# Attention rounds: the subtraction of the row maxima moved to GpSimd, and the values spread by GpSimd and ScalarE together

### What is the reference?

```python
def _diff_attn(x, Wq, Wk, Wv, lq1, lq2, lk1, lk2, Wo, bo):   # B, N, DM, H = 8, 512, 256, 16;  D = 8
    q = (x @ Wq.T).reshape(b, n, H, D, 2).transpose(0, 1, 4, 2, 3).reshape(b, n, 2 * H, D) * D ** (-0.5)
    k = (x @ Wk.T).reshape(b, n, H, D, 2).transpose(0, 1, 4, 2, 3).reshape(b, n, 2 * H, D)
    v = (x @ Wv.T).reshape(b, n, H, 2 * D).transpose(0, 2, 1, 3)
    att = jnp.einsum('bnqd,bnkd->bnqk', q, k)
    att = jnp.nan_to_num(att)
    att = jax.nn.softmax(att.astype(jnp.float32), axis=-1)
    lam = jnp.exp(jnp.sum(lq1 * lk1)) - jnp.exp(jnp.sum(lq2 * lk2)) + LAMBDA_INIT
    att6 = att.reshape(b, n, 2, H, 2, H)
    att2 = att6[:, :, 0, :, 0, :] - lam * att6[:, :, 1, :, 1, :]
    out = jnp.einsum('bnah,bhnd->bnad', att2, v)
    out = _rmsnorm(out) * (1.0 - LAMBDA_INIT)
    return out.reshape(b, n, d) @ Wo.T + bo
```

### Which lines change?

VectorE no longer subtracts the row maxima. GpSimd does (below_top), with the sign turned: maximum minus score. ScalarE bounds that at zero with a Relu and takes the exponential with scale -1. The values' spreading is split: GpSimd fills groups 4 to 7 of Vbd, and ScalarE groups 0 to 3, one activation for each group, scaled by the mask's column. The scaling of the queries, which was a ScalarE activation in every round, moves into the copies that empty PSUM before the rounds. T becomes triple and mx double, VectorE's order in a round changes, and combine and weigh come one round later.

```diff
--- before.py
+++ after.py
@@ -952,7 +952,7 @@
...
-    AREA = TH * DM
+    AREA, BY_ACT = TH * DM, 4
@@ -978,11 +978,10 @@
...
-    Qs = c.sb("Qs", [P, 2, G8, NH], ctx=own)
...
-    T = c.sb("T", [P, 2, 4 * G8, NH], ctx=own)
+    T = c.sb("T", [P, 3, 4 * G8, NH], ctx=own)
...
-    mx = c.sb("mx", [P, 4 * G8], ctx=own)
+    mx = c.sb("mx", [P, 2, 4 * G8], ctx=own)
@@ -1009,8 +1008,10 @@
...
+    bounded = sem("bounded")
...
+    vbd_rest = sem("vbd_rest")
@@ -1034,13 +1035,13 @@
...
-        def empty(n, copy):
+        def empty(n, copy, scaled=None):
...
             if n < V0:
...
-                return copy(q[:, :, 4 * j:4 * j + 4].rearrange("p g n -> p n g"),
-                            bank.rearrange("p (n g) -> p n g", n=4))
+                return (scaled if q is QT else copy)(q[:, :, 4 * j:4 * j + 4].rearrange("p g n -> p n g"),
+                                                     bank.rearrange("p (n g) -> p n g", n=4))
             if n < VT0:
@@ -1101,31 +1102,40 @@
...
-            def normalize(i, s):
+            def below_top(i):
...
+                pool.wait_ge(mx_ready, upto(i))
+                pool.tensor_tensor(T[:, i % 3], mx[:, i % 2].unsqueeze(2).broadcast_to([P, 4 * G8, NH]), T[:, i % 3],
+                                   ALU.subtract).then_inc(t_ready, 1)
...
+            def normalize(i):
...
                 if i >= 2:
...
-                pool.tensor_tensor(PN[:, s].rearrange("p k n a -> p n k a"), T[:, s].rearrange("p n (k a) -> p n k a", k=2),
-                                   Z[:, s].unsqueeze(2).unsqueeze(3).broadcast_to([P, 4 * G8, 2, H_]),
+                pool.tensor_tensor(PN[:, i % 2].rearrange("p k n a -> p n k a"),
+                                   T[:, i % 3].rearrange("p n (k a) -> p n k a", k=2),
+                                   Z[:, i % 2].unsqueeze(2).unsqueeze(3).broadcast_to([P, 4 * G8, 2, H_]),
...
             def spread_v(i, s):
                 if i >= 2:
...
-                pool.tensor_tensor(Vbd[:, s].rearrange("p t (G d) -> p t G d", d=DV),
-                                   VT[:, i, :, :].unsqueeze(2).broadcast_to([P, TH, G8, DV]),
-                                   c.maskV[:].unsqueeze(1).unsqueeze(3).broadcast_to([P, TH, G8, DV]),
-                                   ALU.mult).then_inc(vbd_ready, 1)
+                pool.tensor_tensor(Vbd[:, s].rearrange("p t (G d) -> p t G d", d=DV)[:, :, BY_ACT:, :],
+                                   VT[:, i, :, :].unsqueeze(2).broadcast_to([P, TH, G8 - BY_ACT, DV]),
+                                   c.maskV[:, BY_ACT:].unsqueeze(1).unsqueeze(3).broadcast_to([P, TH, G8 - BY_ACT, DV]),
+                                   ALU.mult).then_inc(vbd_rest, 1)
...
-            for i in range(GB):
-                normalize(i, i % 2)
-                if 2 <= i + 1 < GB:
-                    pool.wait_ge(t_ready, upto(i + 1))
-                    spread_v(i + 1, (i + 1) % 2)
+            for i in range(GB + 1):
+                if i < GB:
+                    below_top(i)
+                if i:
+                    normalize(i - 1)
+                if 2 <= i < GB:
+                    spread_v(i, i % 2)
...
         def _(act):
@@ -1139,6 +1149,9 @@
             def copy(out, in_):
...
+            def scaled(out, in_):
+                return act.activation(out, in_, ACT.Copy, scale=float(D_ ** -0.5))
@@ -1149,19 +1162,22 @@
...
                 if by_act[n]:
...
-                    empty(n, copy).then_inc(empty_a, 1)
...
-            def take_q(i, s):
+                    empty(n, copy, scaled).then_inc(empty_a, 1)
...
+            def exponent(i):
+                act.wait_ge(t_ready, upto(i))
+                act.activation(T[:, i % 3], T[:, i % 3], ACT.Relu).then_inc(bounded, 1)
+                act.wait_ge(bounded, upto(i))
+                act.activation(T[:, i % 3], T[:, i % 3], ACT.Exp, scale=-1.0).then_inc(e_ready, 1)
...
+            def spread_v(i, s):
...
                 if i >= 2:
-                    act.wait_ge(s_ready, upto(i - 2))
-                else:
-                    act.wait_ge(empty_a, h * ACTS + emptied(HD0 + 6))
-                    act.wait_ge(empty_d, h * DVES + emptied(HD0 + 7))
-                act.activation(Qs[:, s], QT[:, i * G8:(i + 1) * G8, :], ACT.Copy, scale=float(D_ ** -0.5)).then_inc(q_ready, 1)
...
-            def exponent(i, s):
-                act.wait_ge(t_ready, upto(i))
-                act.activation(T[:, s], T[:, s], ACT.Exp).then_inc(e_ready, 1)
+                    act.wait_ge(pv_ready, upto(i - 2))
+                for G in range(BY_ACT):
+                    last = act.activation(Vbd[:, s, :, G * DV:(G + 1) * DV], VT[:, i, :, :], ACT.Copy,
+                                          scale=c.maskV[:, G:G + 1])
+                last.then_inc(vbd_ready, 1)
             def take_att(i, s):
@@ -1180,20 +1196,22 @@
...
+            emptied_wait(act, O0 - 2, h)
+            emptied_wait(act, O0 - 1, h)
             for i in range(2):
-                take_q(i, i)
+                spread_v(i, i)
...
             for j in range(GB + 3):
-                if 0 <= j - 1 < GB:
-                    exponent(j - 1, (j - 1) % 2)
                 if 0 <= j - 2 < GB:
...
                 if 0 <= j - 3 < GB:
...
+                if j < GB:
+                    exponent(j)
                 if 0 <= j - 2 < GB:
...
-                if j + 2 < GB:
-                    take_q(j + 2, j % 2)
+                if 2 <= j < GB:
+                    spread_v(j, j % 2)
             def root(u):
@@ -1272,14 +1290,13 @@
             def scores(i, s):
...
-                pe.wait_ge(q_ready, upto(i))
                 if i:
...
-                        last = pe.matmul(SC[NH * j:NH * (j + 1), q, g2 * P:(g2 + 1) * P], Qs[rows, s, g, :],
+                        last = pe.matmul(SC[NH * j:NH * (j + 1), q, g2 * P:(g2 + 1) * P], QT[rows, i * G8 + g, :],
@@ -1307,6 +1324,7 @@
             def weigh(i, s):
...
+                pe.wait_ge(vbd_rest, upto(i))
...
                 if i >= 2:
@@ -1317,15 +1335,15 @@
...
-            for j in range(GB + 2):
+            for j in range(GB + 3):
                 if j + 1 < GB:
...
-                if 0 <= j - 1 < GB:
-                    combine(j - 1, (j - 1) % 2)
                 if 0 <= j - 2 < GB:
-                    turn_o(j - 2, j % 2)
-                if 0 <= j - 1 < GB:
-                    weigh(j - 1, (j - 1) % 2)
+                    combine(j - 2, j % 2)
+                if 0 <= j - 3 < GB:
+                    turn_o(j - 3, (j - 3) % 2)
+                if 0 <= j - 2 < GB:
+                    weigh(j - 2, j % 2)
@@ -1394,49 +1412,51 @@
...
+            def scaled(out, in_):
+                return dve.tensor_scalar(out, in_, float(D_ ** -0.5), None, ALU.mult)
...
                 if not by_act[n]:
...
-                    empty(n, dve.tensor_copy).then_inc(empty_d, 1)
...
-            def clamp(i, s):
+                    empty(n, dve.tensor_copy, scaled).then_inc(empty_d, 1)
...
+            def clamp(i):
...
-                if i >= 2:
-                    dve.wait_ge(norm_ready, upto(i - 2))
-                flat = T[:, s].rearrange("p (r g) n -> p r (g n)", r=4)
+                if i >= 3:
+                    dve.wait_ge(norm_ready, upto(i - 3))
+                flat = T[:, i % 3].rearrange("p (r g) n -> p r (g n)", r=4)
...
-            def lower(i, s):
...
-                flat = T[:, s].rearrange("p (r g) n -> p r (g n)", r=4)
+            def lower(i):
...
+                t = T[:, i % 3]
+                flat = t.rearrange("p (r g) n -> p r (g n)", r=4)
...
-                dve.tensor_reduce(top[:, :, 0], T[:, s], AX.X, ALU.max).then_inc(top_ready, 1)
+                dve.tensor_reduce(top[:, :, 0], t, AX.X, ALU.max).then_inc(top_ready, 1)
...
-                dve.tensor_reduce(mx[:], top[:], AX.X, ALU.min).then_inc(mx_ready, 1)
-                dve.wait_ge(mx_ready, upto(i))
-                dve.scalar_tensor_tensor(T[:, s], T[:, s], FMAX, mx[:].unsqueeze(2).broadcast_to([P, 4 * G8, NH]),
-                                         ALU.min, ALU.subtract).then_inc(t_ready, 1)
+                if i >= 2:
+                    dve.wait_ge(t_ready, upto(i - 2))
+                dve.tensor_reduce(mx[:, i % 2], top[:], AX.X, ALU.min).then_inc(mx_ready, 1)
             def sums(i, s):
...
                 if i >= 2:
...
-                dve.tensor_reduce(Z[:, s], T[:, s], AX.X, ALU.add).then_inc(summed, 1)
+                dve.tensor_reduce(Z[:, s], T[:, i % 3], AX.X, ALU.add).then_inc(summed, 1)
...
             for j in range(GB + 1):
                 if j < GB:
-                    clamp(j, j % 2)
+                    clamp(j)
+                    lower(j)
                 if j:
...
-                if j < GB:
-                    lower(j, j % 2)
...
```

More of the change, by code:

```diff
@@ L1011, in attention @@
     full, empty_a, empty_d = sem("bank_full"), sem("bank_empty_act"), sem("bank_empty_dve")
-    q_ready, blank = sem("q_ready"), sem("blank")
+    blank = sem("blank")
```

(2 more changed lines are left out.)

### Where does the old version spend its time?

One profiled execution on the slowest core, in us unless ns is written; L12 is line 12 of the kernel. 1 busy time (PEld: TensorE's weight loads), 2 busy tenths in 40 slices (PEclk: granted clock), 3 DMA queues, 4 the chain that ended last, 5 costly groups with the idle time before them and its releaser, 6 DMA issues. The chain is left out here.

```text
span 1381.0 us, 23565 instructions
## 1 busy us (share of the span) xinstructions
PE 1083.5 (78%) x9343; PEld 893.2 (65%) x9344; DVE 871.5 (63%) x1500; ACT 578.2 (42%) x966; POOL 379.9 (28%) x287
## 2 busy tenths in 40 slices
PE   6979997988947856656898576666679948499996
PEld 5658887978933655545798246555569948366664
DVE  6687746566478389955554856997564475444443
ACT  6555514434314434342553353443355534433332
POOL 1000002021043148840000332787010021134442
PEclk9999997998978889998899788999989965599999
DMA  7040002000000000001000000000010078523431
GB/s 263 1 129 1 1 0 96 1 1 1 1 1 0 9 16 22 21 2 64 2 1 0 1 1 16 23 23 6 1 65 1 1 273 307 190 92 123 122 125 37
DMA packets 45657, 70.49 MB, mean 51 GB/s; under 512 B 5665, under 2 KB 37170, under 8 KB 45300
## 3 DMA queue, kind: packets, MB, share of 16 engines
q1 hardware_dynamic: 39224, 45.39, 9.8%
q0 software_dynamic: 4992, 19.54, 4.5%
q10 hardware_dynamic: 1344, 4.19, 0.8%
HBM read 48.10 MB, written 17.73 MB: 48 GB/s over the span
## 5 line engine op out<-in xcount | busy, mean ns | idle before, releaser
L1141 ACT COPY at_area<-at_work 128x512 f32<-128x512 f32 (+1 forms) x144 | 98.7, 733 | 95.0 <-PE at_work L1241 41.8
L1117 POOL TENSOR_TENSOR at_Vbd<-at_area,maskV 128x2048 f32<-128x2048 f32 x32 | 117.4, 3671 | 34.0 <-DVE at_T L1420 34.0
L52 DVE TENSOR_TENSOR ml_rT<-ml_r_in,ml_rT 128x512 fp32r<-128x512 f32 x64 | 44.2, 691 | 90.3 <-ACT ml_r_in L1553 90.1
L1282 PE MATMUL at_work<-at_Kbd,at_Qs 32*32 32x128 f32 x2048 | 48.2, 296 | 56.8 <-DVE at_T L1414 52.3
L1164 ACT ACTIVATE at_T<-at_T 128x1024 f32<-128x1024 f32 x32 | 33.8, 1058 | 114.1 <-DVE at_T L1420 114.1
L1282 PEld LDWEIGHTS at_work<-at_Kbd,at_Qs 32*32 32x32 f32 x2048 | 38.9, 111 | 65.3 <-issue 62.0
L1552 ACT ACTIVATE ml_rT<-ml_f,cols 128x512 fp32r<-128x512 f32 x64 | 44.3, 692 | 85.8 <-PE ml_f L47 85.8
L2144 PE MATMUL moe_up<-moe_w,moe_hsT 128*128 x156 | 76.5, 614 | 0.4 <-ACT moe_hsT L2178 0.4
L2163 PEld LDWEIGHTS moe_dn<-moe_w,moe_aT 128*128 128x128 f32 x312 | 59.3, 190 | 25.3 <-issue 19.3
L2163 PE MATMUL moe_dn<-moe_w,moe_aT 128*128 x312 | 73.8, 380 | 0.8 <-ACT moe_aT L2186 0.8
L1241 PE MATMUL at_work<-w_qk,at_area 128*128 128x512 f32 x128 | 66.3, 678 | 9.6 <-ACT at_area L1137 9.6
(11 more groups left out here) (318 smaller groups left out, 3262.8 us busy)
## 6 DMA issues: line engine op xcount, KB each, us to landing
moe_w<-in_moe_w SPq DMA_DIRECT2D x16, 512.0 KB, 10.6
row_dram<-X SPq DMA_DIRECT2D x16, 512.0 KB, 5.1
at_Kbd<-at_area SPq DMA_DIRECT2D x128, 32.0 KB, 1.8
ml_w_in<-in_w SPq DMA_DIRECT2D x4, 1024.0 KB, 6.7
row_dram<-moe_hrow SPq DMA_DIRECT2D x8, 512.0 KB, 7.7
X<-in_x SPq DMA_DIRECT2D x6, 512.0 KB, 9.6
rows<-mod_rows_dram SPq DMA_DIRECT2D x1, 3072.0 KB, 10.5
w_ffn<-in_w_ffn SPq DMA_DIRECT2D x1, 2048.0 KB, 15.8
```

The source lines that it names most:

```text
L52: return eng.tensor_tensor(low, x, high.bitcast(F32), ALU.subtract)
L1117: pool.tensor_tensor(Vbd[:, s].rearrange("p t (G d) -> p t G d", d=DV), VT[:, i, :, :].unsqueeze(2).broadcast_to([P, TH, G8, DV]), c.maskV ...
L1141: return act.copy(out, in_)
L1282: last = pe.matmul(SC[NH * j:NH * (j + 1), q, g2 * P:(g2 + 1) * P], Qs[rows, s, g, :], Kbd[rows, s, :, g, :], start=True, stop=True)
```

### How fast was the old version?

| | us |
|---|---|
| median of 3 runs | 1378.01 |
| lowest to highest | 1373.75 to 1382.12 |
| the profiled execution's own time | 1382.84 |
| span of the profile | 1381.0 |
| busy PE / VectorE / ScalarE / GpSimd | 1083.5 / 871.5 / 578.2 / 379.9 |

### What was predicted before the run?

VectorE was taken to bound the attention's rounds at 6.69 us, then GpSimd at 5.85, saving 27 us over 32 rounds; pipeline ends cost 3: 1378 - 27 + 3 = 1354, stated as 1353; range 1343 to 1364 us.

### What happened to the run time?

Change in run time: -2.7%.

The changed kernel takes 1340.61 us (median of 4 runs, 1340.51 to 1341.82), against 1379.43 us (1373.75 to 1382.12) for the kernel before in the same comparison. The ratio is 0.9726, 95% interval 0.9693 to 0.9758: faster by 38.8 us.

A forecast was written before the change was run, and what follows sets the result against it.

The forecast's parts named there:

- the bound moves from VectorE to GpSimd: Attention's rounds: without the subtraction VectorE has 5.34 us a round, and GpSimd, at 5.66 us, becomes the bound.
- the 5.34 that the prediction had left it: VectorE's work in an attention round once the subtraction is gone: 6.69 - 1.35 = 5.34 us.
- the length of the new round: Attention's rounds: GpSimd's 5.66 us and some waiting, taken as 5.85 us, saving 0.84 us in each of 32 rounds.
- 0.19 us of waiting: Attention's rounds: waiting added to GpSimd's 5.66 us to give 5.85, since three nearly level engines work in program order.
- the price of its operations: GpSimd's three operations in an attention round: 1.91 + 1.91 + 1.84 = 5.66 us.
- priced the subtraction at 1.35 us: Attention's rounds: the subtraction of the maxima, taken from VectorE, frees 1.35 us of its 6.69 us a round.
- The ends of the halves: Deeper pipeline costs about 2 us at each half's end; GpSimd's earlier start gives back about 1; +3 us in the sum.
- The slower case: ScalarE's rounds: if Relu and Exp share no table, two 1.28 us loads a round, ending near 1411 us; slower 0.05.
- 5.1 in the prediction: ScalarE's work in an attention round: 2.8 us, less the queries' 0.42, plus Relu 1.06 and spreading 4 x 0.42.

### Why the change made the kernel faster, and by more than was predicted

**The main cause.** Before, VectorE set the length of the attention's 32 rounds, at 6.75 us each on average; the change takes the subtraction of the maxima from it, and lets ScalarE spread half of the values, so that GpSimd can take the subtraction. The rounds fell to 5.55 us: 36.2 us less in the profile, with 3.2 us lost behind the rounds and 0.8 won ahead of them. With the subtraction alone put back on VectorE, and the Relu gone with it, the kernel took 1368.42 us in place of 1340.61, so 27.8 us of the gain hang on it. Both parts are needed: with all the spreading left on GpSimd and the subtraction there too, it took 1393.01 us, more than before.

**That the bound moves from VectorE to GpSimd: right.** GpSimd was busy 40.00 of 40 us in the changed rounds. With one group more of the eight groups of values on it the round went from 5.60 to 6.09 us and the kernel took 1354.93 us, 14.3 more. With one group less on it VectorE set the round, at 5.36 us, close to the 5.34 that the prediction had left it; the kernel took 1336.56 us. So the changed kernel lies 0.24 us a round above VectorE's own work.

**The step that failed: the length of the new round.** The prediction added 0.19 us of waiting to GpSimd's 5.66 us, because three nearly level engines work in program order, and took 5.85. The round was 5.60 in the middle and 5.55 on average, so the rounds saved 36.2 us in the profile and not 27; 30 intervals of 0.30 us are 9.0 us, the greater part of the 12 us between the 1353 that were forecast and 1340.6. GpSimd didn't wait at all in the middle of the rounds, so the 0.19 us went. The other 0.06 us are the price of its operations: they start 1.86 to 1.87 us apart although their records are 1.89 to 1.91 us long. (The Trainium skill, "Perfetto Trace Analysis", GPSIMD Engine Instruction, says to time this engine by the spacing of starts and not by the records. The trace agrees: three spacings make 5.60 us, three records 5.71.)

**Why it didn't wait.** The third buffer of T, which the prediction left out of its sum. It lets VectorE begin the next scores before the normalization of two rounds ago is done. With two buffers, and every other part of the change in place, the round was 7.96 us and the kernel took 1403.71 us, slower than before.

**A gain that the prediction didn't have: VectorE had been waiting for GpSimd.** It priced the subtraction at 1.35 us, the record. Undisturbed it takes 1.22. In the kernel before, a GpSimd operation was still running when it started, for another 0.27 us in most rounds and 2.74 in each half's first, and it ended 1.08 us after that operation: hence records of 1.35 and of 3.81 us. With the subtraction on VectorE but half the spreading gone from GpSimd, all 32 records were 1.22 to 1.23 us, and the rounds 6.8 us shorter in the profile than before, 5.2 of them in the two first intervals. These 6.8 us are the greater part of the 9.7 us by which that kernel, at 1368.42, is faster than the one before. With each spreading made to start just ahead of the subtraction, the subtraction took 2.76 us and the kernel 1410.31. (The Trainium skill, "SBUF — State Buffer", 'SBUF: two separate sides', states that a VectorE operation with two operands in SBUF and a GpSimd operation that reads SBUF exclude one another for a whole instruction. The 2.76 against 1.22 us agree; here the second operand is only 32 maxima a partition, broadcast.) For the round's balance little was lost by pricing it at 1.35, as VectorE's 5.36 us against the 5.34 predicted show.

**The ends of the halves: about right.** For the deeper pipeline the prediction charged 4 us behind the rounds and gave 1 back ahead of them, +3 in all; the profile shows +3.2 behind the rounds and -0.8 ahead of them.

**The slower case: it didn't come.** Relu and Exp were to cost two table loads a round if they don't share a table. Both traces have 8 table loads in all, and Exp starts 1.09 us after Relu. (The Trainium skill, "ScalarE: Activation LUTs", Table sets, says that cheap functions such as Relu are in every set. The trace agrees: no Relu has a load ahead of it, and the rounds have one load in all, ahead of the second half's first Exp, as they had before.) ScalarE was busy 35.55 of 40 us, 5.0 us a round, against 5.1 in the prediction.

**What stays open.** In the profiles 8.6 us of the difference lie in stages whose code is the same. Some of it is the execution that was profiled; the medians differ by 38.8 us, of which the attention's stages explain 33.8. The interval of the ratio, 33 to 42 us, holds both figures. Whether the remaining 5 us are chance or come with the change isn't shown: six other versions of the kernel, with the same code in these stages, took 889.2 to 894.1 us there, against 897.0 before and 888.4 after.

### What carries over to other kernels?

When a full engine hands a pass to another, reckon the round of every engine anew, and move work on until they are level: here the subtraction's move without the split spreading made the kernel slower. Then look for what lets the engines run apart, a third buffer here; with it, the fullest engine's start-to-start times added up to the round with no allowance for waiting, and without it nothing of the gain was left. A record that is longer than the shortest of its own kind is a hint that the engine waits inside it.

### What did the runs show of the hardware that was not expected?

- A VectorE subtraction over two operands in SBUF that starts during a GpSimd operation waits inside its own record: 1.22 us alone, 1.35 and 3.81 us in the kernel before, 2.76 us when a spreading was laid over it, each time ending 1.07 to 1.08 us after GpSimd's record. VectorE counts as busy meanwhile, so the windows of before showed no such gap. VectorE's second pass over the scores, which reads one operand from PSUM and one from SBUF, took 1.22 to 1.23 us in the changed kernel, with a GpSimd operation running or without.
- ScalarE's records overlap when it has hardly any idle time: with five groups of values on it the round was 5.31 us, where adding the records' lengths had given 5.78.
